# Four attention and expert layers on one core: score steps ahead of the left-over turns, and a new order of the set-up

**Profiler page.** One profiled execution on the slowest core, in us unless ns is written; L12 is line 12 of the kernel. 1 busy time (PEld: TensorE's weight loads), 2 busy tenths in 40 slices (PEclk: granted clock), 3 DMA queues, 4 the chain that ended last, 5 costly groups with the idle time before them and its releaser, 6 DMA issues.

```text
span 1652.5 us, 21989 instructions
## 1 busy us (share of the span) xinstructions
PE 1431.1 (87%) x7236; PEld 1126.9 (68%) x7236; DVE 1022.8 (62%) x2075; ACT 848.3 (51%) x1605; POOL 545.3 (33%) x880
## 2 busy tenths in 40 slices
PE   4798979689999999969989998859999989984993
PEld 3555557455588888745567886648878878764992
DVE  4235479635566666744456776647786778765773
ACT  1133567334555555514458776636655656542662
POOL 7423340332404242440220212152234342343574
PEclk7588999769999999968999999979999999996996
DMA  5211123011433233411121210030000000032973
GB/s 145 56 30 36 39 74 144 19 39 58 134 111 115 77 134 114 148 26 28 50 59 58 77 52 1 1 153 1 1 1 15 1 15 1 1 145 92 380 264 86
DMA packets 67792, 123.15 MB, mean 75 GB/s; under 512 B 10200, under 2 KB 43792, under 8 KB 66399
## 3 DMA queue, kind: packets, MB, share of 16 engines
q1 hardware_dynamic: 43471, 106.20, 19.2%
q10 hardware_dynamic: 21712, 11.08, 2.4%
q0 software_dynamic: 2496, 4.47, 0.8%
HBM read 82.61 MB, written 29.16 MB: 68 GB/s over the span
## 4 chain that ended last, share of the span: by engine, by line
PE 65%; POOL 12%; DVE 12%; issue 7%; ACT 2%; DMA 1%; SPq 0%; POOLq 0%; DVEq 0%; ACTq 0%
PE psum L1914 11%; PE psum L1916 10%; PE psum L1915 10%; PE psum L2146 5%; PE psum L2281 4%; PE psum L2282 4%; PE psum L2283 4%; PE psum L2374 3%; PE psum L2102 2%; PE psum L2103 2%; POOL y_dram L972 2%; POOL slots_dram L941 2%; POOL rstd L860 1%; PE psum L2126 1%; PE psum L1939 1%
## 5 line engine op out<-in xcount | busy, mean ns | idle before, releaser
L1729 DVE TENSOR_TENSOR hhl<-psum,hhl 128x512 fp32r<-128x512 f32 x336 | 230.5, 687 | 81.6 <-ACT hhl L1221 78.7
L1221 ACT ACTIVATE hhl<-psum 128x512 fp32r<-128x512 f32 x336 | 199.2, 593 | 3.4 <-DVE psum L1725 3.2
L1914 PE MATMUL psum<-xh,wl 128*128 128x512 f32 x464 | 189.3, 408 | 3.2 <-DVE hhl L1729 2.5
L1915 PE MATMUL psum<-xl,wh 128*128 128x512 f32 x464 | 184.8, 398 | 0.0
L1916 PE MATMUL psum<-xh,wh 128*128 128x512 f32 x464 | 184.3, 397 | 0.0
L1037 POOL TENSOR_SCALAR shared<-shared,xrd 128x589 f32<-128x589 f32 x128 | 97.8, 765 | 232.1 <-DVE xrd L1817 231.7
L1618 DVE TENSOR_REDUCE topneg<-psum 128x8 f32<-128x616 f32 x96 | 76.6, 798 | 139.6 <-PE psum L2103 139.4
L1211 ACT ACTIVATE psum<-psum 128x512 f32<-128x512 f32 x208 | 120.9, 582 | 71.5 <-PE psum L1916 70.4
L1291 ACT ACTIVATE hhl<-psum 128x512 fp32r<-128x512 f32 (+1 forms) x160 | 95.4, 596 | 115.7 <-PE psum L2374 113.8
L2281 PE MATMUL psum<-hhl,wl 128*128 128x512 f32 x336 | 134.9, 402 | 12.6 <-DVE xn L1749 9.5
L858 POOL TENSOR_SCALAR vpe<-mv 128x4 f32<-128x4 f32 x32 | 8.2, 255 | 411.1 <-DVE mv L1383 410.6
(11 more groups left out here) (399 smaller groups left out, 3697.6 us busy)
## 6 DMA issues: line engine op xcount, KB each, us to landing
w3late<-w_dram SPq DMA_DIRECT2D x24, 768.0 KB
abkb<-w_dram SPq DMA_DIRECT2D x18, 768.0 KB
w_dram<-shared SPq DMA_DIRECT2D x16, 768.0 KB, 5.7
shared<-comb_dram SPq DMA_DIRECT2D x10, 1024.0 KB, 4.6
slots_dram<-late ACTq DMA_DIRECT2D x1, 9792.0 KB, 36.6
shared<-comb_dram SPq DMA_DIRECT2D x24, 256.0 KB
late<-in_f_dram SPq DMA_DIRECT2D x8, 768.0 KB, 5.6
shared<-in_f_dram SPq DMA_DIRECT2D x8, 768.0 KB, 7.3
```

Source lines behind the costliest of these rows:

```text
L1221: a.activation(hh[k % 4], h_bank(f, k), ACT.Copy).then_inc(f.hh_done, 1)
L1729: v.tensor_tensor(hl[k % 4], h_bank(f, k), hh[k % 4].bitcast(f32), ALU.subtract).then_inc(f.h_ready, 1)
L1914: mm(dst, ll, rh, start=start, stop=False)
L1915: mm(dst, lh, rl, start=False, stop=False)
```

**Starting point.**

| what | value |
|---|---|
| time, median of 3 runs | 1652.98 us (1649.09 to 1653.04) |
| the profiled execution | 1654.24 us, its span 1652.5 us |
| TensorE (PE) busy | 1431.1 us, 87% |
| VectorE (DVE) busy | 1022.8 us, 62% |
| ScalarE (ACT) busy | 848.3 us, 51% |
| GpSimd (POOL) busy | 545.3 us, 33% |
| mean granted clock of TensorE | 0.912 |
| chain that ended last | PE 65%, POOL 12%, DVE 12%, issue 7%, ACT 2% |

**Computes.**

```python
x = x + _L0_xattn_ref(_layernorm(x), ctx, ctx, mask_Bx1xSxS2, Wq, bq, Wk, bk, Wv, bv, Wo, bo)  # 16 heads of 8
x = x + _L0_ffn_ref(_layernorm(x), ...)                # top 2 of 8 experts, gelu
x = x + _L1_xattn_ref(_layernorm(x), ctx, mask_BxS2, ...)
x = x + _L1_ffn_ref(_layernorm(x), Wg, Wu, Wd)         # sum of 8 gated experts
x = x + _L2_xattn_ref(ctx, _layernorm(x), ctx, mask_1x1xSxS2, Wq, Wk, Wv, Wo)
x = x + _L2_ffn_ref(_layernorm(x), ...)                # shared expert and top 2 of 8
x = x + _L3_xattn_ref(ctx, _layernorm(x), gamma_media, ..., Wq, bq, Wkv, bkv, Wo, bo)  # 8 heads of 128
x = x + _L3_ffn_ref(_layernorm(x), ...)                # top 2 of 8, gated
# in each of the first three attentions, for each batch and head:
scores = where(mask, -1e15, q @ k.T / sqrt(HD)); attn = softmax(scores); ctx = attn @ v
```

**Patch.** The set-up is put in another order. The copies that stack keys and queries are issued by two engines, `x` and the first mask are loaded on ScalarE's queue, and GpSimd's constants are split into two parts, the second (`head_rows`) behind the first masked keys. Batches 1 to 3 enter within the first stage. Of the eight-head weight products, round 0 stays in the set-up and round 1 goes into steps 8 to 13 of the first stage. Masks 1 to 3 of the first stage are turned at its steps 4, 10 and 15; the masks of the second and third stages are turned within the feed-forward layers before them. At the second and third stages the score step comes first at every step, and the left-over items are put at steps 0, 3 and 9. The first eight score steps take all tiles of one half of the heads and then of the other. The diff, cut to its core:

```diff
         for f in FFNS:
             f.turns = turn_plan(f)
+            for b in range({F0: B, F1: 1, F2: 0}[f]):
+                place(f.turns, f.NK // 2 + 4 * b, ("k", b))
...
-                if l < 2 or b == 0:
-                    place(plan, b + 2 * (b > 0), ("k", b))
+                if l == 0:
+                    if b:
+                        place(plan, 6 * b - 2 - (b == 3), ("k", b))
...
-                    place(plan, at - 2 * UB + 3 if b > 1 else 1, ("q", b))
+                    place(plan, at - 2 * UB + 3 if b > 1 else 2 - min(l, 1), ("q", b))
...
-                place(plan, 14, ("m", 0))
+                place(plan, 18, ("m", 0))
...
+        LEFT = {0: ("back", 3), 3: ("x", 2), 9: ("x", 3)}
+        LEFT_AT = [{0: ("x", 1), 6: ("x", 2), 8: ("turn", 0), 9: ("turn", 1), 10: ("turn", 2), 11: ("ab", 1), 12: ("vo", 1),
+                    13: ("cols", 0), 15: ("x", 3)}, LEFT, LEFT]
...
+        def score_step(m):
+            b, s = m // PRO, m % PRO
+            if b == 0:
+                return b, s % TB, s // TB, 2 * (s % 2)
+            return b, s // 2, s % 2, 0
...
@@ SyncE
-            sp.dma_start(x[:], x_in.rearrange("b (t p) d -> p (b t) d", p=P)).then_inc(x_loaded, 16)
-            sp.dma_start(m0u, mask0.rearrange("b o (t p) k -> p (b o t) k", p=P)).then_inc(mask_loaded, 16)
...
             def stack_keys(l):
+                if l == 0:
+                    sp.wait_ge(kh_done, 1)
+                    for g in range(NG):
+                        copy_keys(sp, 0, g, 1)
                 sp.wait_ge(kl_done, l + 1)
                 for g in range(NG):
-                    for j, src in enumerate((kh, kh, kl)):
...
+                    for j in range(2 if l == 0 else 0, 3):
+                        copy_keys(sp, l, g, j)
...
                 elif f is F0:
-                    sp.wait_ge(cols_ps, 1)
+                    sp.wait_ge(cols_ps, 2)
...
             stack_queries(0, 0)
+            stack_queries(0, 1)
             stack_keys(1)
-            stack_keys(2)
             for l in range(3):
-                if l == 0:
-                    load_weights(F0, 0)
-                    load_weights(F0, 1)
                 for b in range(1, B):
-                    stack_queries(l, b)
+                    if l or b > 1:
+                        stack_queries(l, b)
                     if l == 0 and b == 2:
-                        load_weights(F0, 2)
+                        stack_keys(2)
+                        for e in range(F0.U):
+                            load_weights(F0, e)
...
@@ GpSimd
-            for b in range(NB):
-                enter(0, b)
-                if b == 0:
-                    pool.wait_ge(k3_in[0], 16 * 12)
-                    mask_keys(0, 0)
-            for b in range(1, B):
-                mask_keys(0, b)
+            enter(0, 0)
+            enter(0, 1)
+            pool.wait_ge(k3_in[0], 16 * 12)
+            mask_keys(0, 0)
+            head_rows()
+            mask_keys(0, 1)
+            enter(0, 2)
+            mask_keys(0, 2)
+            mask_keys(0, 3)
+            enter(0, 3)
...
@@ ScalarE
+            a.dma_start(x[:], x_in.rearrange("b (t p) d -> p (b t) d", p=P)).then_inc(x_loaded, 16)
+            a.dma_start(m0u, mask0.rearrange("b o (t p) k -> p (b o t) k", p=P)).then_inc(mask_loaded, 16)
...
+            keys_high(0)
+            act.wait_ge(kh_done, 1)
+            for g in range(NG):
+                copy_keys(a, 0, g, 0)
+            keys_high(1)
+            copy_mask(0, 0, bank(6))
             x_high(0, 0, bank(7))
             q_high(0, 0, bank(6))
-            setup_round(0)
-            for b in range(1, NB):
-                x_high(0, b, bank(b - 1))
-            setup_round(1)
...
+            act.wait_ge(qh_done, 1)
+            for g in range(NG):
+                copy_queries(a, 0, 0, g, 0)
+            keys_high(2)
+            for j in range(3):
+                weights_turned(0, j, bank(j))
+            wide_weights(0, 0, bank(3))
+            wide_weights(0, 1, bank(7))
+            query_cols(0, bank(2)).then_inc(cols_done, 1)
...
@@ VectorE
+            dve.wait_ge(x_loaded, 16)
+            first_stats(0)
+            dve.wait_ge(small_loaded, 48)
+            dve.wait_ge(consts, 1)
+            keys_values(0)
...
+            first_masks()
+            first_stats(1)
+            keys_values(1)
             x_low(0, 0, bank(7))
             q_low(0, 0, bank(6))
...
+            keys_values(2)
+            masks()
+            first_stats(2)
+            first_stats(3)
+            gates_split()
+            wide_weights_low(0, 0, bank(3))
+            wide_weights_low(0, 1, bank(7))
...
@@ TensorE
             queries(0, 0, bank(6))
-            pe.wait_ge(k_free, 3)
-            pe.wait_ge(v_done, 3)
-            products(0)
-            for b in range(1, NB):
-                turn_x(0, b, bank(b - 1))
-            products(1)
...
+            context(2)
+            pe.wait_ge(k_free, 2)
+            pe.wait_ge(v_done, 2)
+            for j in range(3):
+                turn_weights(0, j, bank(j))
+            wide_product(0, 0, bank(3))
+            pe.wait_ge(xl_done, 1)
+            wide_product(0, 1, bank(7))
+            pe.wait_ge(late_loaded, 80)
+            query_columns(0, bank(2)).then_inc(cols_ps, 1)
...
                 else:
-                    pe.wait_ge(xwT_done, 6)
-                    pe.wait_ge(xl_done, NB)
-                    pe.wait_ge(gb_done, 1)
+                    pe.wait_ge(xwT_done, 3)
+                    pe.wait_ge(ab_lo, 1)
+                    pe.wait_ge(cols_done, 1)
                 for n in range(NATT):
-                    if l and n % 2 == 0 and n // 2 < len(FFNS[l - 1].left):
-                        what, b = FFNS[l - 1].left[n // 2]
-                        if what == "back":
-                            turn_back(FFNS[l - 1], b)
-                        else:
-                            enter7(2 * l, b)
                     items = APLAN[l].get(n, [])
                     for what, b in items:
                         if what == "k":
-                            turn_mask(b)
+                            turn_mask(l, b, use6(mask_in, masks_in(l, b)))
                     for what, b in items:
                         if what == "S":
                             scores(b)
+                    what, b = LEFT_AT[l].get(n, ("", 0))
+                    if what == "back":
+                        turn_back(FFNS[l - 1], b)
+                    elif what == "x":
+                        enter7(2 * l, b)
+                    elif what == "turn":
+                        turn_weights(1, b, use7(xwT_done, 3 + b + 1))
+                    elif what in ("ab", "vo"):
+                        wide_product(b, int(what == "vo"), use7(ab_lo, 3 + int(what == "vo")))
+                    elif what == "cols":
+                        wide_columns()
...
```

More of the change, by code:

```diff
@@ L638, in stack_queries @@
                 for g in range(NG):
[L639 to L642, removed]
+                    for j in range(1 if l == b == 0 else 0, 3):
+                        copy_queries(sp, l, b, g, j)
             def load_weights(f, e):
@@ L854, in _, with head_rows @@
-            last.then_inc(consts, 1)
+            g.affine_select(out=tri[:], in_=tri[:], compare_op=ALU.is_ge, fill=0.0, base=-1,
+                            pattern=[[1, NE], [-1, NE]], channel_multiplier=0).then_inc(consts, 1)
+            def head_rows():
+                pool.wait_ge(consts, 1)
+                st.link(g.memset(kst[:, :, :, GW:GW + GAP].bitcast(f32), 0.0))
+                st.link(g.memset(heads_of, 0.0))
+                for first in (0, H):
+                    st.link(g.affine_select(out=heads_of, in_=heads_of, compare_op=ALU.not_equal, fill=1.0, base=-first,
+                                            pattern=[[-1, H], [0, KC]], channel_multiplier=1))
+                spread_heads = heads_of.rearrange("r (p s h) k -> r p s (h k)", p=NP, s=2)
+                for b in range(B):
+                    for s in range(2):
+                        at = s * (GW + GAP)
+                        ins = g.tensor_copy(kst[96:P, b, :, at:at + GW], spread_heads[:, :, s, :])
+                st.link(ins)
+                for s in range(2):
+                    for p in range(NP):
+                        ins = g.tensor_copy(vx[s][:, :, p, :, HD:VC], cmask[:].unsqueeze(3))
+                ins.then_inc(consts, 1)
@@ L1105, in _, with weights_turned, wide_weights @@
-            for l in range(3):
+            def weights_turned(r, j, src):
+                act.wait_ge(xwT_ps, 3 * r + j + 1)
+                if r:
+                    act.wait_ge(ab_ps, 2)
+                a.activation(xwT[:, j * 512:(j + 1) * 512], src, ACT.Copy).then_inc(xwT_done, 1)
+            def wide_weights(r, j, src):
+                w = (ah, bh)[j]
+                act.wait_ge(ab_ps, 2 * r + j + 1)
+                a.activation(w[:, r * 512:(r + 1) * 512], src, ACT.Copy,
```

(65 more changed lines are left out.)

242 lines of the change are left out of this document (97 added, 145 removed).

**Effect.** New time over old: 0.9731, so faster.

| | before | after |
|---|---|---|
| time, median | 1651.03 us (4 runs, 1648.19 to 1653.04) | 1607.14 us (4 runs, 1606.17 to 1609.49) |
| ratio, 95% interval | | 0.9731, 0.9709 to 0.9754 |
| the profiled execution, its span | 1654.24 us, 1652.5 us | 1607.48 us, 1605.7 us |
| mean granted clock of TensorE | 0.912 | 0.931 |

A forecast was written before the change was run, and what follows sets the result against it. The prediction took TensorE to be held up by chains on other engines at the set-up and the two later stage starts. 20 + 18 + 6 = 44 us gave 1609 us, between 1590 and 1632 us in eight cases of ten.

The forecast's parts named there:

- the change takes about 10 us of constants off the front: Set-up: eight copies, head rows and ones beside the values no longer stand ahead of the first score step, about 10 us.
- the first score step near 38 us: Set-up: fewer constants, one batch entered and half the products made put that step 25 us earlier, from 62.74 us.
- The moved half costs 5 us in the stage: First attention stage: 12 transposes, 8 products and the columns moved in cost 5 us, leaving 20 us of the set-up's gain.
- waits of 21 us, 18 of them gained: Second and third stage starts: TensorE waits 7 and 14 us; scores first hide these, about 3 us return.
- save a little: Later stages: masks turned in the layer before save a small, unnumbered amount, counted within the 18 us.
- perhaps 6 us: Second and third stage starts: TensorE's clock was at half speed in both places; its recovery gives perhaps 6 us more.
- The way to the other side: First stage stalls, first layer's weights delayed, set-up gives back 30 us and more; near 1660 us; chance of slower 0.04.

**Why the prediction was right in its sum and wrong in two of its terms.**

**The main cause.** The kernel is 43.9 us faster, chiefly because at the second and third attention stages TensorE no longer stands in front of batches that GpSimd has not normalized yet: with the left-over turns put ahead of the score steps again, and nothing else changed, 29 of the 44 us are lost. TensorE's waits for such batches at the two stage starts came to 21.9 us before, 1.6 us in the changed kernel and 26.3 us with the turns put ahead again. With the masks of those stages turned within them again, 8 us are lost; with both, 32 of the 44 us. The new order of the set-up with its first stage, alone, gains 13 us (8 to 17).

**The sum.** The prediction set 20 us for the set-up and 24 us for the later stages, and came to 1609 us; 1607.1 us was measured. The two terms were off by about 7 to 8 us each, in opposite directions, so the sum is better than its parts, and that is luck. In the traces the new set-up had brought 19.9 us by the first layer where the first mask landed at 19.0 us, and 15.4 us where it landed at 23.6 us with the later stages as before; of these 15.4 us, 1.9 us were lost again up to the third stage and 2.8 us behind it. Why is open.

**The set-up: the step that failed is "the change takes about 10 us of constants off the front".** With GpSimd's constants in one piece ahead of everything again, the first score step came at 39.77 us as in the changed kernel (39.79 us), and the ratio to the kernel before was 0.9713 against 0.9731, no loss. Constants had been on the chain before, but in the new order VectorE waits for x until 11.45 us and for the first mask until 19.04 us anyway, and the constants that were moved back now slow VectorE down where the first score step waits for it (19.97 us from its first mask to its wide weights, against 18.52 us with the constants whole). A cost was subtracted from the old chain without asking what the chain would be once it was gone.

What is at the front now is a load that the change itself moved. On SyncE's queue before, the first mask was issued at 4.2 us and landed 9.1 us later, long before VectorE took it at 33.0 us. On ScalarE's queue it is issued at 1.9 us and landed 17.2 us later, at 19.0 us; in the other traces it landed up to 23.6 us, and with the set-up unchanged the first score step came 20.75 us behind it each time. A kernel that leaves this load on SyncE's queue, or lets VectorE do other work ahead of the mask, was not run.

**The set-up: the first score step near 38 us.** It came at 39.8 us, so this was right in size, but one of the reasons given, the constants, brought nothing. The 22.9 us split by three traces. From 62.7 us before to 55.4 us with the constants, the batches and the second round of products all back, 7.3 us are the new order on VectorE, the loads and the copies on two queues, none of which was undone by itself; the first batch's transposes start at 23.7 instead of 27.3 us there. From 55.4 to 39.8 us, 15.6 us are the batches that no longer enter first together with the second round. The split of the constants adds nothing. Put back one by one, and with the landing of the first mask taken off, the batches cost 5.6 us and the second round 5.5 us; the prediction took 15.6 us mainly for the rest of the products and their columns. The likely reason for the difference is TensorE's wait of 6.3 us for VectorE in the new set-up, which one of the two can fill and both together cannot.

**The moved half costs 5 us in the stage.** Right: with the second round in the set-up the first stage was 5.6 us shorter from first to last unit. But ahead of the first unit it cost only 3.1 us once the later landing of the mask in that trace is taken off, so moving it gained nothing: with the round put back the ratio was 0.97 (0.9675 to 0.9725), no slower than with it moved. That holds while the batches enter within the stage; with both back in the set-up, on whole constants, the ratio rose by 0.0066, 11 us. The batches give part back too: 5.6 us at the first score step became 2.4 us at the first layer. Work that is taken out of a set-up and put into a busy stage is paid there.

**The later stages: waits of 21 us, 18 of them gained.** The mechanism was right and so was the sum, as TensorE's waits for normalized batches fell from 21.9 to 1.6 us, but the reading of the rows was not. In the second stage the prediction took the 7 us between a result added back (326.97 us) and a batch's transposes (334.09 us) for a wait of TensorE. TensorE was idle in only 4.2 us of them and made score steps in the rest; the wait of 7.3 us stood earlier, ahead of the first score step. Nor did all eight score steps stand behind that batch: four had been made. In the third stage the two holes of 7.1 us in the chain were waits of 5.8 and 5.7 us. That the sum still came to 21.9 us, 10.4 and 11.5 us where the prediction had 7 and 14 us, is luck. The timeline before shows it (idle before and releaser in brackets):

```profile
319.94 1.09 PE L1939 MATMUL psum<-ident,xn 128*128 128x128 f32 x4 [7.33 <-POOL xn L891]
...
330.37 0.65 PE L2082 MATMUL psum<-identb,late 128*77 128x128 bf16 x4 [2.36 <-DVE ql L1414]
...
334.09 1.09 PE L1939 MATMUL psum<-ident,xn 128*128 128x128 f32 x4 [1.88 <-POOL xn L891]
```

The chain of waits names what released the next piece, not how long TensorE was idle; the idle time has to be taken from the timeline or the list of waits.

**The later stages: the masks "save a little", the clock "perhaps 6 us".** Undersized. The masks were worth 8 us, nearly all in the second stage, where with four of them back TensorE's clock stayed at half speed until 325 us (4.8 us more busy time for the same matmuls, 2.5 us more idle time). The later stages as a whole brought 32 us against 24 us. Between the traces with the new set-up alone and with the whole change, TensorE has 18.7 us less idle time and 11.0 us less busy time for the same work up to the third stage: the 18 us were right, and the clock gave back nearly twice the 6 us. A further 1.9 us came behind that point.

**The way to the other side** (the first stage stalled behind GpSimd's head rows, 30 us given back) did not happen: the first turned unit followed the row maxima without waiting for the head rows, and the first stage took 101.3 us from first to last unit against 99.9 us before.

**What to carry to other kernels.**

Where an engine takes its work in program order, put work that is ready ahead of work that waits for another engine's chain; three such items at the head of each of two stages cost 29 us here. In the profiled execution 17.6 us of 21.3 us were idle time and the rest the lower clock behind it. Before taking a cost off the front of a set-up, write down what the chain would be without it: here a load and VectorE's own order stood right behind it, and the 10 us were worth nothing. Before comparing two set-ups by one trace each, look at when the load on the chain landed: it moved by 6 us from trace to trace here. Moving work from a half-idle set-up into a nearly full stage gains the difference of its price in the two places, which for 20 small matmuls and their columns was 3.1 us there against 5.6 us here. And two pieces of a set-up may be cheap one by one and not together: those that cost 5.6 and 5.5 us alone cost 15.6 us together here.

**What the hardware showed that was not expected.**

**Small VectorE operations grow several times longer while GpSimd writes its head rows.** In the changed kernel VectorE prepares the later masks and gates between 29 and 39 us, while GpSimd writes the head rows (28.4 to 39 us). One operation on 128x4 numbers took 1.22 us:

```profile
30.57 1.09 DVE L1608 TENSOR_SCALAR late<-shared 128x308 bf16<-128x308 f32 x1
...
31.92 1.22 DVE L1610 TENSOR_SCALAR seen<-seen 128x4 f32<-128x4 f32 x1
...
37.05 0.75 DVE L1624 CAST ghl<-gw 128x16 fp32r<-128x16 f32 x1
```

With the batches first, GpSimd is idle from 30.2 to 34.6 us and then normalizes, and the same three took 0.31, 0.17 and 0.17 us, the last of them beside a GpSimd operation on 128x4 numbers, so not every GpSimd operation slows them:

```profile
32.15 0.31 DVE L1609 TENSOR_SCALAR late<-shared 128x308 bf16<-128x308 f32 x1
...
32.73 0.17 DVE L1611 TENSOR_SCALAR seen<-seen 128x4 f32<-128x4 f32 x1
...
35.90 0.17 DVE L1625 CAST ghl<-gw 128x16 fp32r<-128x16 f32 x1
```

The seven operations on the masks took 4.3 us instead of 1.9 us in all, on the chain to the first score step. The Trainium skill, "SBUF — State Buffer", section "Who interferes with whom", says that the two engines share a pair of ports and that the second to start is held until the first has finished, in some forms of VectorE instruction; the trace agrees in that a tiny operation ends when GpSimd's current one does. GpSimd's second affine select of the head rows ended at 33.11 us and the 1.22 us operation at 33.14 us; GpSimd's eight copies took 0.65 us each on average, and the operations of 0.61, 0.75 and 0.60 us ended 0.66 and 0.63 us apart, at 37.14, 37.80 and 38.43 us.

**One kernel's times fell into groups.** The kernel with the second round in the set-up gave 1599.4, 1600.4, 1606.0 and 1606.6 us; the one with the left-over items ahead gave 1623.6 us once and 1634 to 1640 us three times. With the constants whole it was 1598.5 us once and 1604.2 to 1606.1 us three times. Differences of up to about 5 us between two of these kernels are therefore left undecided here.
